# Two transformer layers on one core: SBUF tensors placed at multiples of 128 bytes instead of 32

## The diff under test

Every allocation of an SBUF tensor gets `align_bytes=LINE` with `LINE = 128`; without it a tensor starts at the next multiple of 32 bytes within each partition. Shapes, instructions, waits and the order of allocation stay. PSUM allocations are not touched. The same edit stands in the local helper `sbuf` of each stage function (one is shown) and in the two classes.

```diff
+LINE = 128
...
 class LayerNorm:
...
-        self.stats = stack.enter_context(nc.sbuf_tensor(name + "_stats", [P, TT, 6], f32))
-        self.mv = stack.enter_context(nc.sbuf_tensor(name + "_mv", [P, TT, 2], f32))
...
-        self.xn = stack.enter_context(nc.sbuf_tensor(name + "_xn", [P, 2, D], f32))
+        self.stats = stack.enter_context(nc.sbuf_tensor(name + "_stats", [P, TT, 6], f32, align_bytes=LINE))
+        self.mv = stack.enter_context(nc.sbuf_tensor(name + "_mv", [P, TT, 2], f32, align_bytes=LINE))
...
+        self.xn = stack.enter_context(nc.sbuf_tensor(name + "_xn", [P, 2, D], f32, align_bytes=LINE))
...
     def sbuf(stack, name, shape, dtype=f32):
-        return stack.enter_context(nc.sbuf_tensor(name, shape, dtype))
+        return stack.enter_context(nc.sbuf_tensor(name, shape, dtype, align_bytes=LINE))
```

More of the change, by code:

```diff
@@ L67, in __init__ @@
         self.nc, self.m = nc, m
-        self.stats = stack.enter_context(nc.sbuf_tensor(name + "_stats", [P, TT, 6], f32))
-        self.mv = stack.enter_context(nc.sbuf_tensor(name + "_mv", [P, TT, 2], f32))
-        self.std = stack.enter_context(nc.sbuf_tensor(name + "_std", [P, TT], f32))
-        self.rstd = stack.enter_context(nc.sbuf_tensor(name + "_rstd", [P, TT], f32))
-        self.xn = stack.enter_context(nc.sbuf_tensor(name + "_xn", [P, 2, D], f32))
+        self.stats = stack.enter_context(nc.sbuf_tensor(name + "_stats", [P, TT, 6], f32, align_bytes=LINE))
+        self.mv = stack.enter_context(nc.sbuf_tensor(name + "_mv", [P, TT, 2], f32, align_bytes=LINE))
+        self.std = stack.enter_context(nc.sbuf_tensor(name + "_std", [P, TT], f32, align_bytes=LINE))
+        self.rstd = stack.enter_context(nc.sbuf_tensor(name + "_rstd", [P, TT], f32, align_bytes=LINE))
+        self.xn = stack.enter_context(nc.sbuf_tensor(name + "_xn", [P, 2, D], f32, align_bytes=LINE))
         self.stats_done = sem(name + "_stats_done")
@@ L787, in sbuf @@
         def sbuf(name, shape):
-            return stack.enter_context(nc.sbuf_tensor(name, shape, f32))
+            return stack.enter_context(nc.sbuf_tensor(name, shape, f32, align_bytes=LINE))
         self.nc, self.m = nc, m
```

## The computation

```python
x = L0_attn_hidden_states
xn = _layernorm(x, axis=-1)
x = x + _L0_attn_ref(xn, ...) + _L0_ffn_ref(xn, ...)   # linear attention with decay, 32 heads of 128; kernel + LoRA
xn = _layernorm(x, axis=-1)
x = x + _L1_attn_ref(xn, ...) + _L1_ffn_ref(xn, ...)   # softmax attention, 32 heads of 128; binary SwiGLU, 1792 wide
return x
```

## Baseline

| | |
|---|---|
| measured, median of 3 | 2792.58 us (2790.78 to 2795.43) |
| span of the profiled execution | 2790.4 us |
| PE (TensorE matmul) busy | 2715.4 us (97%), 14090 matmuls |
| PEld (weight loads) busy | 2294.3 us (82%) |
| DVE (VectorE) busy | 1756.8 us (63%) |
| ACT (ScalarE) busy | 1748.3 us (63%) |
| POOL (GpSimd) busy | 643.1 us (23%) |
| DMA | 128.40 MB, mean 46 GB/s; queue q1 13.4% of 16 engines |

### One profiled run, no edit

The page is one execution under the profiler, slowest core; times in us unless marked ns, Lnnn a source line. Parts: engine busy times, 40 slices in busy tenths (PEclk is TensorE's granted clock), DMA queues, the critical chain, the costliest instruction groups (busy, mean ns, idle before and its releaser), DMA issues. The chain is left out here.

```text
span 2790.4 us, 41402 instructions
## 1 busy us (share of the span) xinstructions
PE 2715.4 (97%) x14090; PEld 2294.3 (82%) x14090; DVE 1756.8 (63%) x2670; ACT 1748.3 (63%) x2614; POOL 643.1 (23%) x393
## 2 busy tenths in 40 slices
PE   8999999999999999978999999999999999998999
PEld 6888888888888888867888888888888888886777
DVE  4455555555555555556777777777777777775665
ACT  2665566655566666636777877777777777773332
POOL 4422233222233333321111111101111111103221
PEclk9999999999999999988999999999999999999999
DMA  3211111111111111010000000000000000003221
GB/s 113 97 46 53 57 47 49 57 57 57 57 57 57 57 57 52 23 60 8 31 30 30 30 30 30 0 30 30 30 30 30 30 30 30 1 21 106 91 90 45
DMA packets 40064, 128.40 MB, mean 46 GB/s; under 512 B 5280, under 2 KB 5408, under 8 KB 39648
## 3 DMA queue, kind: packets, MB, share of 16 engines
q1 hardware_dynamic: 40032, 128.00, 13.4%
HBM read 125.88 MB, written 2.10 MB: 46 GB/s over the span
## 5 line engine op out<-in xcount | busy, mean ns | idle before, releaser
L46 PE MATMUL pQK<-xT_hi,w_hi 128*128 128x512 f32 x1024 | 414.1, 404 | 4.3 <-DVE xT_lo L116 2.0
L47 PE MATMUL pQK<-xT_lo,w_hi 128*128 128x512 f32 x1024 | 407.2, 398 | 0.0
L48 PE MATMUL pQK<-xT_hi,w_lo 128*128 128x512 f32 x1024 | 406.1, 397 | 0.0
L46 PE MATMUL pV<-wv_hi,xT_hi 128*128 128x256 f32 x1024 | 291.4, 285 | 0.0
L47 PE MATMUL pV<-wv_lo,xT_hi 128*128 128x256 f32 x1024 | 287.9, 281 | 0.0
L48 PE MATMUL pV<-wv_hi,xT_lo 128*128 128x256 f32 x1024 | 287.2, 280 | 0.0
L506 POOL TENSOR_TENSOR sq_acc<-sq_acc,sq 128x512 f32<-128x512 f32 x64 | 82.9, 1295 | 794.5 <-ACT sq L562 794.5
L957 POOL TENSOR_TENSOR w_lo<-raw,w_hi 128x512 fp32r<-128x512 f32 x64 | 82.2, 1307 | 771.5 <-ACT w_hi L989 771.5
L46 PEld LDWEIGHTS pQK<-xT_hi,w_hi 128*128 128x128 f32 x1024 | 193.9, 189 | 48.6 <-issue 3.2
L48 PEld LDWEIGHTS pQK<-xT_hi,w_lo 128*128 128x128 f32 x1024 | 193.5, 189 | 47.1
L626 DVE TENSOR_TENSOR pr<-pS,decay 128x512 f32<-128x512 f32 (+1 forms) x128 | 74.0, 620 | 250.6 <-PE pS L48 248.3
(11 more groups left out here) (220 smaller groups left out, 7222.9 us busy)
## 6 DMA issues: line engine op xcount, KB each, us to landing
raw<-in_w SPq DMA_DIRECT2D x32, 768.0 KB, 4.4
raw_v<-in_v SPq DMA_DIRECT2D x32, 512.0 KB, 5.4
raw_o<-in_o SPq DMA_DIRECT2D x32, 512.0 KB, 4.3
raw<-in_w SPq DMA_DIRECT2D x32, 512.0 KB, 5.8
sw<-in_sum_w SPq DMA_DIRECT2D x32, 336.0 KB, 3.0
sm<-in_sum_m SPq DMA_DIRECT2D x32, 336.0 KB, 3.4
acc<-in_fw SPq DMA_DIRECT2D x14, 512.0 KB, 3.6
acc<-in_fm SPq DMA_DIRECT2D x14, 512.0 KB, 4.5
```

The source lines that it names most:

```text
L46: nc.tensor.matmul(dst, a_hi, b_hi, start=first, stop=False)
L47: nc.tensor.matmul(dst, a_hi, b_lo, start=False, stop=False)
L48: return nc.tensor.matmul(dst, a_lo, b_hi, start=False, stop=last)
```

## Forecast, written ahead of the run

The prediction took TensorE to bound the kernel. Its terms, 0 ns for matmul pace and small gains on exposed waits, summed to 0 to -2 us on 2792.6 us; it forecast 2792 us, range 2785 to 2798 us.

## Timing with the edit

Faster: a run takes 0.81% less time than it did.

The changed kernel takes 2769.93 us (median of 4 runs, 2768.72 to 2771.59), against 2792.6 us before: a ratio of 0.9919, with a 95% interval of 0.9907 to 0.9931. It is faster by 0.8%.

The account below looks back on a forecast made before the run.

Parts of the forecast that it names:

- What bounds the kernel: Middle of layer 0: TensorE busy 889.00 of 900 us, so only its reading speed or a few waits could move the time.
- No phase stands out, so I put nothing on these terms: 14090 matmuls times 0 ns: All TensorE matmuls: a tensor's row start modulo 128 was taken not to alter their time, 0 ns each.
- The two waits that the prediction priced: TensorE's exposed waits, 7.8 us for `lbs` and 8.8 us for `wf_lo`; together forecast at 0 to -2 us.
- The wait for `lbs`: First matmul's 7.8 us wait; 0.8 us less if aligned rows landed a tenth sooner.
- The SwiGLU wait for `wf_lo`: SwiGLU stage, 8.8 us in all; to stay unless the 1503 ns of the operation on `wf` falls.
- The way to slower: SwiGLU stage: same-phase reads meet; 28 `wf` calls, 250 ns more each, add 7 us; slower by over 0.2%: chance 0.09.
- 0.80 for no change: Whole kernel: chance 0.80 that the time stays within 0.2%.
- 0.11 for faster: Whole kernel: chance 0.11 that it gets faster by over 0.2%.

## Looking back

### Why the prediction was wrong

**The main cause.** TensorE bounds the kernel, and the 512-column matmuls of `xT` with the projection weights follow each other 6 ns sooner: 233.6 ns from start to start before, 227.6 ns after, with gaps over 262 ns left out, since they hold waits. Before, the address of the weights within a partition lay 160 bytes (modulo 256) from that of the streamed `xT`; aligning everything to 128 happened to make that 0. The 4447 matmuls whose distance went from 160 to 0 take 21.1 us less, and the kernel is 22.7 us faster (2792.6 to 2769.9). It is the distance and not the alignment: with every tensor 32 bytes off the aligned place, and all distances kept, the kernel took 2770.2 us; with `xT` moved by 160 bytes in the kernel before, to distance 0 and to no multiple of 64, 2775.5 us; with all aligned to 128 but `xT` 128 bytes further, 2784.7 us; with only the weights moved, by 128 bytes 2787.0 us and by 64 bytes 2791.5 us.

**What bounds the kernel: right.** The prediction read that TensorE runs matmul after matmul, 186 ns each, and that the change could move the time only through how fast TensorE reads, or through the few waits. That is where the time came from: 4823 matmuls in the 900 us that had held 4771.

**"No phase stands out, so I put nothing on these terms: 14090 matmuls times 0 ns": the step that failed.** The argument compared 397 ns for `xT` (0 modulo 128) with `w` (32) against 398 ns for `pt` (64) with `v1` (96), and looked at each tensor's own place. Both pairs are at the same distance, 160 modulo 256, so they were bound to agree whatever the distance costs. Pairs at distance 0 stood in the same view of the kernel before. Its groups by form in the SwiGLU stage:

```profile
L46 PE MATMUL pQK<-xT_hi,wf_hi 128*128 128x512 f32 x112 | 46.0, 411 | 8.8 <-DVE wf_lo L1435 8.8
...
L47 PE MATMUL pQK<-xT_lo,wf_hi 128*128 128x512 f32 x112 | 45.3, 405 | 0.0
...
L46 PE MATMUL pS<-of_hi,gf_hi 128*128 128x512 f32 x112 | 43.8, 391 | 0.8 <-DVE xres L1431 0.8
L47 PE MATMUL pS<-of_lo,gf_hi 128*128 128x512 f32 x112 | 43.8, 391 | 0.0
```

Same shape, same count, same stage: 405 ns where `wf` and `xT` are 160 apart, 391 ns where `gf` and `of` are 0 apart. The means overstate what distance costs: after the change, with `wf` and `xT` 0 apart, the 405 ns became 398. The term should have been about 4447 x 6 ns = 27 us, less what is given back. The second thing missed is that the mean of a matmul hides a small change of pace: a mean of 400 ns with starts 234 ns apart has 166 ns of overlap in it, so 6 ns is 1.5% of the mean and 2.6% of the pace.

**What was given back.** A quicker TensorE waits longer for the others: its idle time (span less busy time) rose by 8.1 us, from 75.0 to 83.1 us. The two waits that grew most, before:

```profile
PE pS L46 <- DVE v_lo L668: 12.0, 14, 0.9
...
PE pQK L1241 <- DVE sq_lo L1123: 3.4, 2, 3.2
```

and after:

```profile
PE pS L47 <- DVE v_lo L669: 14.4, 14, 1.0
...
PE pQK L1242 <- DVE sq_lo L1124: 7.7, 16, 3.2
```

The 256-column matmuls became slower: 352.8 to 355.8 us for the values from `xT`, whose distance went from 96 to 0, and 68.1 to 73.0 us for the rest. Of that rest, 384 matmuls of layer 0's scores and mixes, with operands 0 apart both times, rose from 45.1 to 47.5 us, so the distance between a matmul's own operands does not explain them.

**The two waits that the prediction priced: small, as it said.** The wait for `lbs` went from 7.8 to 7.2 us, where 0.8 us less was the forecast. The SwiGLU wait for `wf_lo`, which was to stay, went from 8.8 to 10.8 us.

**The way to slower: it did not come.** The fear was that engines that read at the same phase meet more often, and that the 1503 ns of the operation on `wf` would rise by 250 ns. It fell to 1434 ns. VectorE's busy time rose from 1756.8 to 1763.4 us, with layer 0's `v_lo` at 703 ns in place of 685.

**The chances.** 0.80 for no change rested on one comparison of two pairs that could not differ; 0.11 for faster was too little for a term that multiplies 14090 instructions on the bounding engine.

### What to carry to other kernels

- Before putting 0 ns on an instruction that runs thousands of times, compare starts, over pairs that differ in the thing in question.

### What the runs showed of the hardware

- **The pace of a matmul depends on where its operands lie against each other.** In a stretch without waits the quick pace is 227 ns (2.27 us for ten), with distances of 0 modulo 256, and whether the operands stand at 0 or at 32 modulo 128. A second pair shows it: `g1` with `o1` in layer 1 took 233.1 and 232.9 ns in the two kernels with a distance of 32, and 226.7 to 226.9 ns in the five with 0. The Trainium skill, "SBUF — State Buffer", section "A bandwidth-pool intuition that's wrong (but worth ruling out)", gives TensorE a second independent read port for loading weights. By that alone the place of the weights should not matter; in the run that moved only the weights by 128 bytes the projections' pace went from 227.6 to 232.4 ns, so here it does, and the measurement decides. Whether a port, a bank or something else holds the stream back is not shown.
- **The quick pace is still above the figure for a matmul by itself.** 226 and 227 ns are by far the commonest gaps of 512-column matmuls in the kernel after, at a granted clock of 1.00. The Trainium skill, "TensorE: Matmul & The Clock Gate", section "Back-to-back issue gap", has 512 columns / 2.4 GHz + 2.5 ns, about 216 ns, for a matmul by itself at the full clock, and about 131 ns for one in a stream of weight loads and matmuls. These float32r matmuls are such a stream, and none of their common gaps comes near 131 ns: the measurement decides. They take about 11 ns more than the 216; what takes these 11 ns is not shown.
- **Open: distance 0 does not make every matmul quick.** The 2507 matmuls of 512 columns whose distance was 0 before and after gained 4.4 us all the same (588.5 to 584.1 us). With only `xT` moved by 160 bytes, the 512-column matmuls at distance 0 that do not stream `xT` went from 229.2 to 227.9 ns, so what stands around a matmul acts on it too. In layer 0's scores, 0 apart in every run, the 512-column matmuls took 232.0 ns before and 226.7 ns after, but the 256-column ones 117.4 and 123.2 ns; all 704 of them together took 112.0 and 111.7 us, so there the time only moved from one width to another. And the 192 matmuls of `sq1` with `ones_r` in layer 1, 0 apart too, stayed at 231 to 234 ns in all seven kernels.
- **Open: which weights count.** Where one kind of operand follows another, the matmul's own weights and those of the one behind lie at different distances. After the change the gap was 232.5 ns with 0 and 128 (126 matmuls) and 232.3 ns with 128 and 0 (64). With 0 and 64, in the run with only `xT` moved by 160 bytes, it was 226.0 ns (63), against 233.4 ns with both at 64. And `v1` with `pt`, at 128 after the change, was not tried at 0.
